# The down products' stage with its bias split moved from GpSimd to ScalarE and TensorE, and a new order of the attention part's tasks

### Which function is being tuned?

```python
x = x + L0_ffn(L0_cond(cond, x))      # recurrence over 64 steps, then a quantized gated FFN
x = x + L1_ffn(L1_cond(x, cond))      # attention and MLP in hyperbolic space, then an fp6 linear layer

# L0_ffn: 8-bit levels; the largest magnitude of h over the whole tensor sets its scale
xq = act_fake_quant(h_t, clip_x)
h  = act_fake_quant(silu(xq @ Wg.T) * (xq @ Wu.T), clip_down)     # 704 columns
y  = h @ Wd.T

# L1_cond: adaLN parts from cond, then
xm = expmap0(layer_norm(logmap0(x)) * (1 + sc_msa) + sh_msa)
q, k, v = heads of plin(xm, w, b)     # plin = expmap0(logmap0(x) @ w + b)
attn = softmax(q k / sqrt(16)); x = mobius_add(x, expmap0(g_msa * logmap0(plin(attn v, w_o, b_o))))
xm = expmap0(layer_norm(logmap0(x)) * (1 + sc_mlp) + sh_mlp)
ff = plin(plin(xm, w_f1, b_f1), w_f2, b_f2)                        # 256 -> 1024 -> 256
x = mobius_add(x, expmap0(g_mlp * logmap0(ff)))

# L1_ffn: blocks of 32 rounded to fp6 e2m3, times a weight rounded likewise, plus a bias
out = fp6(x) @ fp6(W).T + bias
```

### What does the change do?

In `ffn` both groups that ScalarE does not level are VectorE's. GpSimd's chain of splitting instructions is gone: ScalarE writes a bf16 part from PSUM, TensorE forms the sums again and subtracts the parts kept so far (products with rows of minus one), and that goes round twice. TensorE's bias products move behind the first group's down products; ten unused bf16 products follow at its end. GpSimd adds two of the four tile pairs to `xm`, VectorE the other two, and the moments' order follows. In `attention_mlp` the lists of all four engines have a new order, 28 unused matmuls stand where there were 69, the unused products ahead of the list are four and not seven, the table load is moved to the end of ScalarE's part of `ffn`, and GpSimd's semaphore clearing stands behind its constants. The lists of ScalarE and VectorE are left out below.

```diff
+        twos = m.sb("twos", [P, 3 * SPLIT])
+        minus = m.sb("minus", [P, 3 * SPLIT], BF16)
         pd = [m.ps(f"pd{i}", [P, 512]) for i in range(OWN_TILES // 2)]
         pb, pq = m.ps("pb", [P, 2 * D]), m.ps("pq", [P, 512])
-        KEEPING = 5
+        pbb = m.ps("pbb", [P, 512])
+        KEEPING, TAIL = 5, 10
...
+        ADD_POOL = 2
         JORDER = (IC - 1, *range(IC - 1))
-        BY_VECTOR, BY_POOL = JORDER[2], JORDER[-2]
-        BY_SCALAR = [j for j in JORDER if j not in (BY_VECTOR, BY_POOL)]
-        FIRST, LATER = (BY_SCALAR[0], BY_VECTOR, BY_SCALAR[1], BY_POOL), BY_SCALAR[2:]
+        BY_VECTOR = (JORDER[2], JORDER[-2])
+        BY_SCALAR = [j for j in JORDER if j not in BY_VECTOR]
+        FIRST, LATER = (BY_SCALAR[0], *BY_VECTOR, *BY_SCALAR[1:-1]), BY_SCALAR[-1:]
 
         def level_done(eng, j):
 
-            if j == BY_VECTOR:
-                eng.wait_ge(rounded, 1)
-            elif j == BY_POOL:
-                eng.wait_ge(pool_rounded, 1)
+            if j in BY_VECTOR:
+                eng.wait_ge(rounded, BY_VECTOR.index(j) + 1)
             else:
                 eng.wait_ge(whole_ready, BY_SCALAR.index(j) + 1)
-
...
-            pe.wait_ge(ones_ready, 1)
-            nc.tensor.matmul(pq[:, 0:1], ones[:, :], k["bsq"][:, :], start=True, stop=True).then_inc(bb_ready, 1)
-            nc.tensor.matmul(pb[0:1, :], ones[:, 0:1], k["bsum"][:, :], start=True, stop=True).then_inc(bias_summed, 1)
-            for j in FIRST:
+            def biases(kept):
+
+                width = 2 * SPLIT + 1
+                areas = [(pb[0:width, 0:D], ones[:, 0:width], k["bsum"][:, 0:D], slice(0, D)),
+                         (pb[0:width, D:2 * D], twos[:, 0:width], k["bsum"][:, D:2 * D], slice(D, 2 * D)),
+                         (pq[0:width, D:2 * D], ones[0:1, 0:width], k["bmx"][0:1, :], slice(2 * D, 3 * D))]
+                for bank, lhs, rhs, cols in areas:
+                    last = nc.tensor.matmul(bank, lhs, rhs, start=True, stop=not kept)
+                    if kept:
+                        split = slice(0, (kept - 1) * SPLIT + 1)
+                        last = nc.tensor.matmul(bank, minus[split, 0:width], k["parts"][split, cols], start=False, stop=True)
+                last.then_inc(bias_summed, 1)
+
+            for at, j in enumerate(FIRST):
                 level_done(pe, j)
                 for n in range(OWN_TILES):
                     down(j, n)
+                if at == 0:
+                    pe.wait_ge(ones_ready, 3)
+                    nc.tensor.matmul(pbb[:, 0:1], ones[:, :], k["bsq"][:, :], start=True, stop=True).then_inc(bb_ready, 1)
+                    biases(0)
             for j in LATER:
                 level_done(pe, j)
             for n in range(0, OWN_TILES, 2):
@@ -1106,14 +1113,23 @@
                     for tile in (n, n + 1):
                         last = down(j, tile)
                 last.then_inc(down_ready, 1)
+            for kept in (1, 2):
+                pe.wait_ge(part_kept, kept)
+                biases(kept)
+            pe.wait_ge(b_kept, 1)
+            for n in range(TAIL):
+                nc.tensor.matmul(pbb[:, :], k["wgt"][:, 0, 0, 0:P], k["wgt"][:, 0, 0, 0:HR], start=True, stop=True)
 
         @block.scalar
         def _(act):
             for j in BY_SCALAR:
                 nc.scalar.activation(lev[:, j, columns(j)], k["own"][:, j, columns(j)], ACT.Copy, scale=k["hinv"][:, j:j + 1]).then_inc(level_ready, 1)
-            act.wait_ge(bias_summed, 1)
-            for v in range(2):
-                nc.scalar.activation(k["bg"][0:1, v * D:(v + 1) * D], pb[0:1, v * D:(v + 1) * D], ACT.Copy, scale=float(v + 1)).then_inc(bg_kept, 1)
+            nc.scalar.preload_act_table_set("natural_log_exp_and_others")
+            for n in range(3):
+                row = slice(n * SPLIT, n * SPLIT + 1)
+                act.wait_ge(bias_summed, n + 1)
+                nc.scalar.activation(k["parts"][row, 0:2 * D], pb[row, :], ACT.Copy)
+                nc.scalar.activation(k["parts"][row, 2 * D:3 * D], pq[row, D:2 * D], ACT.Copy).then_inc(part_kept, 1)
 
         def add_x(engine, n, done):
             rows = slice(2 * n, 2 * n + 2)
@@ -1121,50 +1137,60 @@
 
         @block.gpsimd
         def _(pool):
+            pool.memset(ones[:, :], 1.0).then_inc(ones_ready, 1)
+            pool.memset(twos[:, :], 2.0).then_inc(ones_ready, 1)
+            pool.memset(minus[:, :], -1.0).then_inc(ones_ready, 1)
             clear(pool, k["spent"])
-            pool.memset(ones[:, :], 1.0).then_inc(ones_ready, 1)
-            shift(pool, BY_POOL, pool_shifted)
-            shift_back(pool, BY_POOL, pool_shifted, pool_rounded)
-
-            joined, last = slice(0, 2 * D), slice(2 * D, 3 * D)
-            c = Chain(pool, split)
-            pool.wait_ge(bg_kept, 2)
-            c.add(pool.tensor_copy(k["parts"][0:1, joined], k["bg"][0:1, :]))
-            c.do(pool.tensor_copy(k["parts"][0:1, last], k["bmx"][0:1, :]))
-            c.add(pool.tensor_tensor(rest[:, joined], k["bg"][0:1, :], k["parts"][0:1, joined], ALU.subtract))
-            c.do(pool.tensor_tensor(rest[:, last], k["bmx"][0:1, :], k["parts"][0:1, last], ALU.subtract))
-            c.do(pool.tensor_copy(middle[:, :], rest[:, :]))
-            c.do(pool.tensor_copy(k["parts"][32:33, :], middle[:, :]))
-            c.do(pool.tensor_tensor(rest[:, :], rest[:, :], middle[:, :], ALU.subtract))
-            c.do(pool.tensor_copy(k["parts"][64:65, :], rest[:, :]))
-            for n in range(OWN_TILES // 2 - 1):
+            for n in range(ADD_POOL):
                 pool.wait_ge(down_read, n + 1)
                 add_x(pool, n, x_pool)
 
         @block.vector
         def _(dve):
-            nc.vector.tensor_scalar(lev[:, BY_VECTOR, :], k["own"][:, BY_VECTOR, :], k["hinv"][:, BY_VECTOR:BY_VECTOR + 1], None, ALU.mult).then_inc(shifted, 1)
-            for at, j in enumerate(BY_SCALAR):
-                if at == 1:
-                    dve.wait_ge(shifted, 1)
-                    nc.vector.tensor_copy(hq[:, BY_VECTOR, :], lev[:, BY_VECTOR, :]).then_inc(rounded, 1)
-                dve.wait_ge(level_ready, at + 1)
+            def level(n):
+                j = BY_VECTOR[n]
+                nc.vector.tensor_scalar(lev[:, j, :], k["own"][:, j, :], k["hinv"][:, j:j + 1], None, ALU.mult).then_inc(levelled, 1)
+
+            def rounded_by_vector(n):
+                dve.wait_ge(levelled, n + 1)
+                nc.vector.tensor_copy(hq[:, BY_VECTOR[n], :], lev[:, BY_VECTOR[n], :]).then_inc(rounded, 1)
+
+            def rounded_for_scalar(n):
+                j = BY_SCALAR[n]
+                dve.wait_ge(level_ready, n + 1)
                 nc.vector.tensor_copy(hq[:, j, columns(j)], lev[:, j, columns(j)]).then_inc(whole_ready, 1)
+
+            level(0)
+            rounded_for_scalar(0)
+            rounded_by_vector(0)
+            level(1)
+            rounded_for_scalar(1)
+            rounded_by_vector(1)
+            for n in range(2, len(BY_SCALAR)):
+                rounded_for_scalar(n)
+            dve.wait_ge(bb_ready, 1)
+            nc.vector.tensor_copy(k["bb"][:, :], pbb[:, 0:1]).then_inc(b_kept, 1)
             for n in range(OWN_TILES // 2):
                 dve.wait_ge(down_ready, n + 1)
                 nc.vector.tensor_tensor(scaled[:, 2 * n:2 * n + 2, :], pd[n][:, :].rearrange("p (r d) -> p r d", r=2),
                                         k["dscale"][:, :].unsqueeze(1).broadcast_to([P, 2, D]), ALU.mult).then_inc(down_read, 1)
+
+            def moments(n):
+
+                for tile in (2 * n, 2 * n + 1):
+                    nc.vector.bn_stats(stats[:, tile, :], k["xm"][:, tile, :]).then_inc(stats_ready, 1)
+
+            dve.wait_ge(x_pool, 1)
+            moments(0)
             dve.wait_ge(down_read, OWN_TILES // 2)
-            add_x(nc.vector, OWN_TILES // 2 - 1, x_dve)
-            dve.wait_ge(bb_ready, 1)
-            nc.vector.tensor_copy(k["bb"][:, :], pq[:, 0:1]).then_inc(b_kept, 1)
-
-            for n in (0, 1, 2, 3, OWN_TILES - 2, OWN_TILES - 1, 4, 5):
-                if n >= OWN_TILES - 2:
-                    dve.wait_ge(x_dve, 1)
+            for n in range(ADD_POOL, OWN_TILES // 2):
+                add_x(nc.vector, n, x_dve)
+            for n in range(1, OWN_TILES // 2):
+                if n < ADD_POOL:
+                    dve.wait_ge(x_pool, n + 1)
                 else:
-                    dve.wait_ge(x_pool, n // 2 + 1)
-                nc.vector.bn_stats(stats[:, n, :], k["xm"][:, n, :]).then_inc(stats_ready, 1)
+                    dve.wait_ge(x_dve, n - ADD_POOL + 1)
+                moments(n)
             dve.wait_ge(stats_ready, OWN_TILES)
             for n in range(OWN_TILES):
                 nc.vector.bn_aggr(k["mv"][:, n, :], stats[:, n, :]).then_inc(aggr, 1)
...
@@ -1298,35 +1324,35 @@
 
 ORDER = {
     "pool": (
-        "zeros.0 zeros.1 su.0 zeros.2 su.1 su.2 su.3 qk0.0 zeros.3 qk0.1 "
```

(34 more changed lines are left out.)

### What did one profiled run look like?

One profiled execution on the slowest core, in us unless ns is written; L12 is line 12 of the kernel. 1 busy time (PEld: TensorE's weight loads), 2 busy tenths in 40 slices (PEclk: granted clock), 3 DMA queues, 4 the chain that ended last, 5 costly groups with the idle time before them and its releaser, 6 DMA issues. The chain is left out here.

```text
span 422.9 us, 8809 instructions; the slowest of 8 cores (419.4 to 422.9 us)
## 1 busy us (share of the span) xinstructions
PE 375.2 (89%) x2753; PEld 268.8 (64%) x2753; DVE 313.9 (74%) x867; ACT 261.5 (62%) x762; POOL 240.6 (57%) x473
## 2 busy tenths in 40 slices
PE   6899999999999998999999997289987977787876
PEld 6799899999999995333333344136554644454664
DVE  3366656666677765799999997583888699699883
ACT  1344444444555557999999964035375888687861
POOL 4355466777776551699999964921212335255670
PEclk9899999999999999999999999769999899899999
DMA  7999223324650003920000000049002030000002
GB/s 183 257 263 308 88 76 86 100 66 75 113 150 3 2 0 71 185 47 0 2 1 1 2 0 2 0 117 178 4 2 92 10 101 3 0 0 2 2 26 74
DMA packets 23349, 28.46 MB, mean 67 GB/s; under 512 B 1603, under 2 KB 18950, under 8 KB 23302
## 3 DMA queue, kind: packets, MB, share of 16 engines
q1 hardware_dynamic: 23296, 27.90, 26.4%
q10 hardware_dynamic: 6, 0.00, 0.0%
HBM read 26.75 MB, written 1.15 MB: 66 GB/s over the span
## 5 line engine op out<-in xcount | busy, mean ns | idle before, releaser
L371 PE MATMUL s_gsum<-k_hs,k_w0t 128*128 128x128 f32 x512 | 78.9, 291 | 0.0
L357 PE MATMUL s_gsum<-k_hs,k_w0t 128*128 128x128 f32 x504 | 71.8, 286 | 0.1
L371 PEld LDWEIGHTS s_gsum<-k_hs,k_w0t 128*128 128x128 f32 x512 | 68.0, 193 | 1.5
L949 ACT ACTIVATE k_rows<-a_pg,k_wxscale 128x512 f32<-128x512 f32 x88 | 66.3, 865 | 0.2
L357 PEld LDWEIGHTS s_gsum<-k_hs,k_w0t 128*128 128x128 f32 x504 | 62.0, 193 | 4.1 <-ACT k_hs L501 2.5
L569 POOL TENSOR_SCALAR s_hleak<-k_hs,k_leak 128x128 f32<-128x128 f32 x126 | 49.3, 392 | 21.0 <-ACT k_hs L501 18.6
L501 ACT ACTIVATE k_hs<-s_gsum 128x128 f32<-128x128 f32 x128 | 35.6, 278 | 35.5 <-DVE s_gsum L714 34.8
L871 POOL TENSOR_TENSOR k_rows<-a_up,k_rows 128x512 f32<-128x512 f32 x39 | 49.0, 1275 | 3.9 <-ACT a_up L954 3.9
L900 PE MATMUL a_pg<-a_xq,k_wgt 128*128 128x512 bf16 x160 | 47.8, 380 | 3.5 <-DVE k_rows L989 1.6
L512 DVE TENSOR_TENSOR s_gsum<-s_gsum,k_hs 128x128 f32<-128x128 f32 x64 | 19.1, 299 | 42.6 <-ACT s_gsum L496 37.9
L512 POOL TENSOR_TENSOR s_drive<-s_gate,k_hs 128x128 f32<-128x128 f32 x64 | 29.1, 455 | 37.4 <-ACT s_gate L496 24.7
(11 more groups left out here) (382 smaller groups left out, 770.1 us busy)
## 6 DMA issues: line engine op xcount, KB each, us to landing
k_hs<-in_x_turned_dram SPq DMA_DIRECT2D x15, 512.0 KB, 6.1
k_rows<-g_rows SPq DMA_DIRECT2D x12, 512.0 KB, 12.9
s_wada<-in_L_cond_w_ada_dram SPq DMA_DIRECT2D x1, 1536.0 KB, 8.8
k_rows<-in_L_cond_w_f_dram SPq DMA_DIRECT2D x1, 1024.0 KB, 10.9
k_rows<-n_L_cond_w_f_turned_dram SPq DMA_DIRECT2D x1, 1024.0 KB, 16.7
k_xm<-in_x_own_dram SPq DMA_DIRECT2D x1, 1024.0 KB, 8.6
t_qbd<-in_L_cond_w_f_dram SPq DMA_DIRECT2D x2, 512.0 KB, 3.9
t_qbd<-n_L_cond_w_f_turned_dram SPq DMA_DIRECT2D x2, 512.0 KB, 4.9
```

The lines of the kernel that those rows point to most:

```text
L357: last = nc.tensor.matmul(gsum[t % 2][c][:, 0:P], k["w0t"][:, kc, c * P:(c + 1) * P], state_in(t, kc), start=False, stop=(kc == C - 1))
L371: nc.tensor.matmul(gsum[t % 2][c][:, 0:P], k["w0t"][:, C + kc, c * P:(c + 1) * P], x_step(t, kc), start=False, stop=False)
L949: nc.scalar.activation(silu[:, n % SILU, :], pg[n % NB][:, :], ACT.Silu, scale=k["wxscale"][:, j:j + 1]).then_inc(silu_ready, 1)
```

### How long did it take before?

| | |
|---|---|
| time, median of 3 runs | 424.02 us (424.0 to 424.4) |
| the profiled execution: its time, its span | 424.64 us, 422.9 us |
| busy share of the span | PE 89%, VectorE 74%, ScalarE 62%, GpSimd 57% |
| chain that ended last, by engine | VectorE 15%, PE 8%, ScalarE 5%, issue 3%, GpSimd 2% |
| page, PE busy in 40 slices | `6899999999999998999999997289987977787876` |
| page, granted clock in 40 slices | `9899999999999999999999999769999899899999` |
| page, VectorE in 40 slices | `3366656666677765799999997583888699699883` |

### Did it help?

New time over old: 0.970, so faster.

The changed kernel takes 411.2 us (410.6 to 412.4, four runs) where the kernel before, beside it, takes 424.1 us: a ratio of 0.970, 95% interval 0.968 to 0.972, or 12.9 us less. The forecast was 414.5 us. In some executions of these kernels the cores of one die show a lower clock than the others and take longer; such executions are left out of the ratios.

What follows compares the result with a forecast made beforehand. GpSimd was taken to bound the down products' stage, TensorE the attention part's start, VectorE next in the attention part. Terms 3 + 5 + 0.4 + 2 - 1, about 9.5 us less, gave 414.5 us, range 409 to 419.5.

Steps and rivals of the forecast that it cites:

- The new order gives 2 us, and VectorE takes back 1: Attention part behind its start: 28 unused products for 69 and the new order save 2 us; VectorE, next bound, takes back 1.
- The stage ends about 3 us earlier: Down products' stage: with the split and one level off GpSimd, it ends near 273.4 in place of 276.3.
- About 5 us at the attention part's start: With four unused products and the clock kept up, the first transposition follows its input: about 5 us less.
- The 0.4 us for the table load: Moving the table load was forecast to give 0.4 us, a separate term of the sum.
- VectorE will take part of it back: Attention part: VectorE is the next bound and was expected to take back 1 us of the gains.
- The strongest rival: Clock at half in first products, falling between stages; new order stalls VectorE; gains eaten, about 426 us; slower given 0.04.

### Why the direction was right and the gain came from elsewhere

**The main cause: with the new task lists VectorE waits less in the attention part, and its instructions meet GpSimd's less often.** The lists alone, in the kernel before, took it from 424.0 to 414.8 us; everything else of the change with the old lists kept took it from 425.0 to 422.3. From the start of the attention part to VectorE's last instruction the lists alone cut its idle time from 31.0 to 24.1 us and its busy time from 113.1 to 109.2, over the same instructions (core 0). The swap of the lists shows that they are the cause; that about two thirds of it are waits and one third longer instructions is read from the traces. The two halves of the change are nearly independent: 0.979 times 0.993 is 0.972, and the whole change measured 0.970 (0.968 to 0.972).

**"The new order gives 2 us, and VectorE takes back 1": the step that failed.** It is the term that was mis-sized: net 1 us was forecast for everything behind the first transposition, and it measured 7.5 us (132.0 to 124.5, medians over cores). The 2 us came from one row of unused matmuls on the chain (1.53 us for six), as if their number were what the order was worth. It is not: with the old lists, thinning 69 unused matmuls to 28 left the time at 423.0 us against 422.3, and with the new lists, putting back 69 gave 409.0, no slower than the change's 411.2. What was worth something was where tasks stand relative to each other. One pair accounts for about a third of it: ScalarE's copy of the joined weights stood ahead of a logarithm and waited 2.56 us for TensorE, and VectorE stood 3.12 us for the logarithm. With only this copy moved back in the old lists the kernel took 0.985 of the time of the kernel before in place of 0.993, 3.6 us less, and the stretch behind the first transposition 130.6 us in place of 133.4. This could have been looked for in advance: up to the last output VectorE's waits in the kernel before (core 0), without the one of 6.4 us for the very first projection, come to 9.7 us (2.4, 2.2, 1.6, 1.6, 1.4 and 0.5), 1.6 of them that for the logarithm, and a new list can remove any of them. With the new lists alone, and again without that for the first projection, they come to 3.4 us.

**"The stage ends about 3 us earlier": missed.** VectorE's part was right: GpSimd's split had held it, and its moments now end 14.8 us into the stage in place of 18.1. (One price was too low: a level costs VectorE 0.74 us and then 0.68 for the cast, and not 0.78. Its reads began 7.7 us into the stage, forecast was 7.4.) TensorE's bias rounds were over in time too, 13.7 us into the stage on core 0 and 15.0 on core 5. But the stage is a block that ends with its last engine, and the forecast gave the ten unused products behind those rounds no time. With them TensorE runs to 16.3 to 19.4 us, and the median of the stage is 18.7 us, against 18.6 before; without them the stage took 15.3 to 16.7 us. The second bias round and the ten products took 2.5 and 2.3 us on a core whose granted clock stayed at 1.00 in the stage, and 3.8 and 4.2 us on one with 0.82.

**"About 5 us at the attention part's start": right, in amount and in mechanism.** The first transposition came 11.4 us behind the start before and 6.5 us now. The seven unused products had taken 8.97 us at a clock of 0.71, and four at full clock take 3.67. The number alone, with the clock left low, gave 3.2 us of it (the kernel before with four products: 8.2 us to the first transposition, and 422.0 us in time beside 425.0). With the ten products taken out the four took 6.57 us, which is what the clock adds. But this was bought by the time that the stage lost in the step above: from the stage's start to the first transposition it is 25.2 us with the ten and 24.7 without. So the two steps together gave about 5 us (30.0 to 25.2) where 8 were forecast. The 0.4 us for the table load lie inside this term and were not measured apart; the scaling of the first input began 5.3 us behind the part's start in place of 5.6.

**"VectorE will take part of it back": right, but not in every run.** With the old lists the first transposition is 4.9 us earlier in the attention part, but the rest takes 133.4 us in place of 132.0, and the whole gains 2.6 us. With the new lists the rest takes 122.5 us behind the old start and 124.5 behind the new one, 2 us taken back. But with 69 unused matmuls in the new lists it takes 122.4 us behind the same new start, nothing taken back. The trace shows where the loss can come from: with the earlier start VectorE is busy for 5.9 us ahead of the first transposition in place of 8.1 (new lists), and does the difference behind it. What the change's own profile has besides is a stretch at a clock of 0.81, which that with 69 has not.

**That the time came out near the forecast is in part luck.** Two misses of opposite sign met in the sum: about 3 us that the stage did not give, and 6.5 us more than forecast behind the first transposition.

**The strongest rival, that the clock falls where unused products are gone and the new order stalls VectorE,** did not come about: the clock of the attention part behind the first transposition was 0.98 and 0.94 in its two halves before and after (core 0). That stalls by a wrong order are real and large is shown all the same: with TensorE's new list beside the three old ones the kernel took 454.4 us, 32 us more than with the old four.

**Still open:** which of the other swaps give the rest of the 9 us (about 5.5, after the one copy), as only one task was moved by itself. Why all eight cores of the change's own profile had a granted clock of 0.81 for 7 to 15 us, from 9 to 12 us behind the first transposition on, and none in that of the kernel with 69 unused matmuls, where the two run the same lists; that stretch is where the 1.3 us between their last outputs on core 0 begins. And whether the ten unused products are worth having: without them one execution took 409.6 us, and the cores that kept their clock a median of 406.0 us against 408.6, but the other executions had cores at a lower clock, and the two kernels were not timed beside each other.

### What carries over to other kernels?

Where engines work through fixed lists, price a new order by the waits of the engine that is nearest to full, not by what happens to lie on the chain: list its single waits, find for each what stood ahead of the awaited task in the other engine's list, and ask whether that one had to. A task that nobody needs yet and that waits for another engine (weight work, a copy out of a long accumulation) belongs behind all that is ready. Look too at equal instructions of that engine that take unequal time, for such time counts as busy and no wait shows it. The Trainium skill, "Trainium Architecture — The Big Picture", section "Inside one NeuronCore", says that the engines run in parallel, each with its own instruction stream, and meet only through semaphores; the trace agrees, with 3.12 us of VectorE's idle time behind one copy of 0.60 us.

Lists are made for each other: change all or check each against the others, for TensorE's changed alone cost 32 us here. And count what is put at the end of a block, unused products too, at the clock that the engine will have there, since the slowest engine ends the block for all.

### What did the runs show of the hardware?

VectorE's instructions took longer where GpSimd worked beside them. With the old lists, in the kernel before (core 0), an instruction on 128x2 elements took 1.27 us: it began 0.03 us behind GpSimd's multiplication of 128x512 and ended with it. With the new lists, where GpSimd did nothing at that time, the same instruction took 0.16 us:

```profile
349.08 1.28 POOL L1513 TENSOR_TENSOR t_y<-t_y,k_rows 128x512 f32<-128x512 f32 x1 [0.93 <-DVE t_y L2006]
349.11 1.27 DVE L1258 SCALAR_TENSOR_TENSOR k_ln<-k_mv,k_ln 128x2 f32<-128x2 f32 x1
...
350.41 0.16 DVE L1258 SCALAR_TENSOR_TENSOR k_ln<-k_mv,k_ln 128x2 f32<-128x2 f32 x1
```

On every core the four instructions of this form took a mean of 0.99 us with the old lists and 0.16 with the new ones, and the sixteen of 64x256 elements that fill `t_vbd` 0.63 and 0.42. Together that is 6.7 us; other instructions became longer by some, and 3.9 us are left.

The same instructions at nearly the same spacing met different clocks on different cores of one execution. In the stage before the attention part core 0 kept a granted clock of 1.00 through bias products with a gap of 0.94 us, and its ten products of 512 columns in bf16 took 2.33 us (0.23 each); core 5 had 0.82 over the stage, that is, full clock (2.4 GHz) and then the half (1.2 GHz), and they took 4.20 us (0.42 each). The stage took 16.3 and 19.4 us. TensorE's lines on core 0 and then on core 5:

```profile
268.34 2.33 PE L1121 MATMUL b_pbb<-k_wgt 128*128 128x512 bf16 x10
```

```profile
270.35 4.20 PE L1121 MATMUL b_pbb<-k_wgt 128*128 128x512 bf16 x10
```

And the clock mattered little where VectorE is the bound: core 4 of the kernel before had 0.81 in nearly all of the attention part and took 132.8 us from the first transposition to the end, where cores near 0.96 took 132.0.
